# A decoder layer for 32 sequences: the feed forward follows the attention in one block, and the last batch's scores alternate between two bank pairs

## What was changed

Both pipelines stand in one block. The feed forward has no tiles of its own: it takes tiles of the attention's early stages that its last batch no longer needs, and their semaphores, whose counts go on from 32 (`base=B`). Each engine's program continues with `ffn.<engine>(..., head=False)`. What the feed forward does first for batch 0 is pulled into the attention's last steps as a "head": the loads of `o`, `x1b` and the weights, the moments, the normalisation and the turn of `on`, and ScalarE's table load. For the last batch, odd pairs of the exp scores go to `n_pair`, whose maxima are taken by then.

```diff
 class Step:
     def after(self, off, lag=0):
         n = self.t - off - lag + 1
-        return min(n, self.batches) if self.i is None else R * self.i + n
+        return self.base + (min(n, self.batches) if self.i is None else R * self.i + n)
...
+        busy = [BANK["turn_o0"], BANK["turn_o1"]]
+        free = [i for i in range(3) if i not in busy][0]
+        old.banks = [psum[1 + i] for i in range(3) if i != free] + [psum[1 + free]]
+        ffn = feed_forward(nc, w, psum, old, x1_dram, o_dram, wo, wr_t, wk_t, wv_t, out)
+        def in_turn(st, j, off):
+            return st.i is None and st.t - off == B - 1
+        def tiles_free(eng):
+            eng.wait_ge(o_set, B)
+            eng.wait_ge(q_lo, B)
+            eng.wait_ge(x1b_done, B)
+            eng.wait_ge(x1_out[(B - 1) % R], 16 * len(range((B - 1) % R, B, R)))
...
 # sync: step()
+                if st.i is None and st.t == B + 3:
+                    tiles_free(sp)
+                    ffn.sync(sp, head=True)
 # tensor: exp_scores()
-                if j > 0 or st.past(off):
+                if j > 0 and in_turn(st, j, off):
+                    pe.wait_ge(max_done[-1], B)
+                    if j > 1:
+                        pe.wait_ge(exp_done[j - 2], B)
+                elif j > 0 or st.past(off):
                     pe.wait_ge(exp_done[j - 1], st.after(off, int(j == 0)))
+                pair = n_pair if in_turn(st, j, off) and j % 2 else t_pair
 # tensor: end of attend()
+                if half == 1 and st.i is None and st.t - off == B - 1:
+                    pe.wait_ge(o_set, B)
+                    pe.wait_ge(v_done, B)
+                    pe.wait_ge(mT_done, B)
+                    ffn.tensor(pe, head=True)
 # tensor: after run_steps
+            pe.wait_ge(heads_done[0], B)
+            pe.wait_ge(heads_done[1], B)
+            ffn.tensor(pe, head=False)
 # scalar: exps()
+                if j == PAIRS - 1 and st.i is None and st.t - off == B - 1:
+                    tiles_free(act)
+                    ffn.scalar(act, head=True)
 # vector and gpsimd: step()
+                if st.i is None and st.t == B + 4:
+                    tiles_free(v)
+                    ffn.vector(v, head=True)
...
-    nc.all_engine_barrier()
-    nc.clear_and_free_semaphores(sems)
-    nc.all_engine_barrier()
...
+def feed_forward(nc, w, psum, old, x1_dram, o_dram, wo, wr_t, wk_t, wv_t, out):
+    o = old.x_sb
+    x1b = ring(old.sq[:].rearrange("p s i n -> p (s i n)"))
+    x2, y = (ring(late[:, i * R * ST * D:(i + 1) * R * ST * D]) for i in range(2))   # late is probs
+    wo_sb, wr, wk = (cut(weights, i * DC * D, DC, D) for i in range(3))              # weights is spec
+    on, onT, gelu, o2, centred, h = old.kv_cross, old.kv, old.bound, old.unit_q, old.sums, old.g_cross
+    v_bank, (r_bank, k_bank, on_bank), wo_bank, h_bank, scaled_bank = psum[0], old.banks, psum[4], psum[5], psum[6]
...
+        # sync, head
+            for b in range(R):
+                sp.wait_ge(old.o_out[b], 16)
+                sp.dma_start(o[:, b], rows_of(o_dram, b)).then_inc(o_in[b], 16)
+                sp.wait_ge(old.x1_out[b], 16)
+                sp.dma_start(x1b[:, b], rows_of(x1_dram, b)).then_inc(x1b_in[b], 16)
+                for to, source, done in HEAD_WEIGHTS[b]:
+                    sp.dma_start(to, source.rearrange("(c p) n -> p c n", p=P)).then_inc(done, 16)
+        # tensor, head
+            pe.wait_ge(on_done, B + 1)
+            turn(on_bank, on, on_turned)
+        # scalar, head
+            nc.scalar.preload_act_table_set("gelu_and_others")
+            normalise(Step(0, base=B), 0, 0, o[:, 0], on, on_done)
+        # vector, head
+            v.memset(hT[:, :, 0:2], 0.0).then_inc(pad_set, 1)
+            v.wait_ge(o_in[0], Step(0, base=B).dma_after(0))
+            row_stats(Step(0, base=B), 0, 0, o[:, 0])
+            row_moments(Step(0, base=B), 0, 0, on_done)
+        # gpsimd, head
+            inv_std(Step(0, base=B), 0, 0, on_done)
```

More of the change, by code:

```diff
@@ L1 @@
 from contextlib import ExitStack
+import math
 import numpy as np
@@ L60, with __init__ @@
 class Step:
-    def __init__(self, t, i=None, batches=B):
-        self.t, self.i, self.batches = t, i, batches
+    def __init__(self, t, i=None, batches=B, base=0):
+        self.t, self.i, self.batches, self.base = t, i, batches, base
     def live(self, off):
@@ L94, in in_registers, with run_steps @@
             eng.to_reg(value)
-def run_steps(eng, step, first, loop_first, loop_steps, end, batches=B):
+def run_steps(eng, step, first, loop_first, loop_steps, end, batches=B, base=0):
     for t in range(first, loop_first):
-        step(Step(t, batches=batches))
+        step(Step(t, batches=batches, base=base))
     with eng.Fori(0, loop_steps // R) as i:
         for j in range(R):
-            step(Step(loop_first + j, i, batches))
+            step(Step(loop_first + j, i, batches, base))
     for t in range(loop_first + loop_steps, end):
-        step(Step(t, batches=batches))
+        step(Step(t, batches=batches, base=base))
 def decoder_kernel(nc, x, ctx, attn_w, attn_b, wq, wk, wv, wo, rows, columns, wr_t, wk_t, wv_t, dft, idft, tri,
@@ L191, with decoder @@
 OFF = {name: off for off, name in PIECES}
-def attention(nc, w, psum, n_pair, t_pair, single, x, ctx, q_dram, k_dram, m_dram, x1_dram, o_dram):
+def decoder(nc, w, psum, n_pair, t_pair, single, x, ctx, q_dram, k_dram, m_dram, x1_dram, o_dram, wo, wr_t, wk_t, wv_t,
+            out):
     with ExitStack() as stack:
@@ L197, in sb @@
             return stack.enter_context(nc.sbuf_tensor(name, list(shape), dt))
[L199 removed]
         def sem(name):
[L202 to L203 removed]
+            return stack.enter_context(nc.semaphore(name))
         x_sb = sb("x_sb", [P, R, ST, D])
@@ L493, in _ @@
                 sp.wait_ge(q_out[r], n)
+            ffn.sync(sp, head=False)
         @block.tensor
@@ L649, in exp_scores @@
                         rows = side(c, 0, KROWS + MROWS)
-                        last = pe.matmul(t_pair[:, 512 * c + s * S:512 * c + (s + 1) * S],
+                        last = pe.matmul(pair[:, 512 * c + s * S:512 * c + (s + 1) * S],
                                          k_stack[rows, r, j, s * P:(s + 1) * P], q_stack[rows, r, j],
@@ L942, in _ @@
             run_steps(act, step, FIRST_STEP, LOOP_FIRST, LOOP_STEPS, END_STEP)
+            ffn.scalar(act, head=False)
         @block.vector
@@ L1193, in _ @@
             run_steps(v, step, 1, LOOP_FIRST, LOOP_STEPS, END_STEP)
+            ffn.vector(v, head=False)
         @block.gpsimd
@@ L1298, in step @@
             def step(st):
+                if st.i is None and st.t == B + 4:
+                    tiles_free(pool)
+                    ffn.gpsimd(pool, head=True)
                 add_heads(st, 0, 5)
@@ L1327, in _ @@
             run_steps(pool, step, FIRST_STEP, LOOP_FIRST, LOOP_STEPS, END_STEP)
-    nc.all_engine_barrier()
-    nc.clear_and_free_semaphores(sems)
-    nc.all_engine_barrier()
[L1336 to L1426, removed]
-        @block.tensor
-        def _(pe):
-            def turn(bank, source, done):
@@ new lines, in _, with rows, ring, cut @@
+            ffn.gpsimd(pool, head=False)
+def feed_forward(nc, w, psum, old, x1_dram, o_dram, wo, wr_t, wk_t, wv_t, out):
+    def rows(t):
+        return t[:].rearrange("p s n -> p (s n)")
+    def ring(t):
+        return t.rearrange("p (r s n) -> p r s n", r=R, s=ST)
+    def cut(t, first, *shape):
+        n = math.prod(shape)
+        names = "abc"[:len(shape)]
+        return t[:, first:first + n].rearrange(f"p ({' '.join(names)}) -> p {' '.join(names)}",
+                                               **dict(zip(names[1:], shape[1:])))
+    o = old.x_sb
+    x1b = ring(old.sq[:].rearrange("p s i n -> p (s i n)"))
+    late = old.probs[:].rearrange("p h s n -> p (h s n)")
+    x2, y = (ring(late[:, i * R * ST * D:(i + 1) * R * ST * D]) for i in range(2))
+    weights = old.spec[:].rearrange("p s i n -> p (s i n)")
+    wo_sb, wr, wk = (cut(weights, i * DC * D, DC, D) for i in range(3))
+    wv = cut(old.mag[:].rearrange("p s i n -> p (s i n)"), 0, DC, D)
+    hT = cut(old.inv[:].rearrange("p s i n -> p (s i n)"), 0, DC, S + 2)
+    on, onT, gelu, o2, centred, h = old.kv_cross, old.kv, old.bound, old.unit_q, old.sums, old.g_cross
+    diff, xr, xk, tanh, relu, gated = old.g_sb, old.h_sb, old.h2, old.x1, old.cT, old.x1b
+    k2 = cut(old.qT, 0, DC, S)
+    small = old.kv_odd[:].rearrange("p s n -> p (s n)")
+    stats = cut(small, 0, 3, ST, 6)
+    moments = cut(small, 36, 3, ST, 2)
+    guard = small[:, 48:51]
+    var_eps, rstd, neg_mean, shift = (cut(small, 52 + 6 * i, 3, ST) for i in range(4))
+    v_bank, (r_bank, k_bank, on_bank), wo_bank, h_bank, scaled_bank = psum[0], old.banks, psum[4], psum[5], psum[6]
+    wo_in, w_in, pad_set = old.aw_in[0], old.raw_in, old.buffers_set
+    WO_IN, W_IN, PAD_SET = 16 + 16, 16 * RAW_LOADS + 16 * 3, BUFFERS + 1
+    x1b_in, o_in, y_out = old.c_in, old.x_in, old.k_out
```

(203 more changed lines are left out.)

339 lines of the change are left out of this document (108 added, 231 removed).

## What the kernel has to compute

```python
def attn(x):      # bound spectra, summed over the sequence
    q, k, v = (unit_projection(x @ W.T + b) for W, b in ...)   # fft, magnitude 1, ifft
    return unbind(cumsum(bind(k, v), axis=1), q)

def xattn(Q, K):  # 16 heads of 16
    Qp, Kp = Q @ Wq + bq, K @ Wk + bk
    Vp = Kp @ Wv + bv
    O = Qh + softmax(Qh @ Kh.T / 4) @ Vh
    O = layernorm(O, g0, b0)
    O = O + gelu(O @ Wo + bo)
    return layernorm(O, g1, b1)

def ffn(x):
    x_prev = shift(x, 1)                       # zero at the first token
    xr = mu_r * x + (1 - mu_r) * x_prev        # xk likewise with mu_k
    return sigmoid(xr @ W_r.T) * (relu(xk @ W_k.T) ** 2 @ W_v.T)

x = x + attn(layernorm(x))
x = x + xattn(layernorm(x), ctx)
x = x + ffn(layernorm(x))
```

## The kernel as it stood

| | |
|---|---|
| median of 3 runs | 1222.59 us (1222.08 to 1222.78) |
| the profiled execution: time, span | 1222.45 us, 1220.1 us |
| PE busy | 1118.5 us, 92% |
| DVE busy | 1030.2 us, 84% |
| ACT busy | 907.2 us, 74% |
| POOL busy | 583.6 us, 48% |
| last product with V in the attention ends | 915.07 us |
| first matmul group of the feed forward (`f_on` turned) | 929.99 us |

### Its profile

One profiled execution on the slowest core, in us unless ns is written; L12 is line 12 of the kernel. 1 busy time (PEld: TensorE's weight loads), 2 busy tenths in 40 slices (PEclk: granted clock), 3 DMA queues, 4 the chain that ended last, 5 costly groups with the idle time before them and its releaser, 6 DMA issues. The chain is left out here.

```text
span 1220.1 us, 27874 instructions
## 1 busy us (share of the span) xinstructions
PE 1118.5 (92%) x8868; PEld 886.8 (73%) x8868; DVE 1030.2 (84%) x2333; ACT 907.2 (74%) x1479; POOL 583.6 (48%) x974
## 2 busy tenths in 40 slices
PE   4578999999999999999999999988773999999997
PEld 3466777777777777777777777775432788888886
DVE  6668999999999999999999999996502898898985
ACT  1555788988888888888888888885442676776764
POOL 4354445544455445554455445552102556565562
PEclk8878999999999999999999999998866999999999
DMA  4055677557765677657775677655303222323221
GB/s 128 18 130 116 148 161 171 134 135 160 158 164 126 150 158 164 143 127 161 157 173 125 143 158 161 149 119 138 69 12 121 70 87 94 103 78 103 91 82 44
DMA packets 135738, 150.42 MB, mean 123 GB/s; under 512 B 10112, under 2 KB 115072, under 8 KB 135680
## 3 DMA queue, kind: packets, MB, share of 16 engines
q1 hardware_dynamic: 135680, 149.70, 51.2%
HBM read 89.37 MB, written 60.29 MB: 123 GB/s over the span
## 5 line engine op out<-in xcount | busy, mean ns | idle before, releaser
L1025 DVE TENSOR_REDUCE neg_max<-n_pair 128x4 f32<-128x1024 f32 x256 | 311.8, 1218 | 34.0 <-PE n_pair L633 33.8
L734 ACT ACTIVATE probs<-t_pair 128x1024 f32<-128x1024 f32 x256 | 263.0, 1027 | 92.6 <-PE t_pair L650 73.0
L633 PE MATMUL n_pair<-k_stack,q_stack 48*128 48x256 f32 x1024 | 127.1, 326 | 17.1 <-DVE neg_max L1025 13.9
L650 PE MATMUL t_pair<-q_stack,k_stack 51*128 51x256 f32 x1024 | 122.9, 319 | 13.6 <-ACT probs L734 8.7
L668 PE MATMUL bank<-probs,v_sb 128*32 128x256 f32 x2048 | 134.1, 406 | 0.0
L633 PEld LDWEIGHTS n_pair<-k_stack,q_stack 48*128 48x128 f32 x1024 | 78.4, 187 | 59.4 <-issue 24.0
L1295 POOL TENSOR_TENSOR o_sb<-q_rows,heads 128x256 f32<-128x256 f32 x64 | 46.8, 732 | 143.9 <-DVE heads L1040 143.8
L565 PE MATMUL bank<-wf,hT 128*128 128x512 f32 x384 | 111.4, 429 | 4.4 <-DVE hT L1005 2.6
L650 PEld LDWEIGHTS t_pair<-q_stack,k_stack 51*128 51x128 f32 x1024 | 80.0, 192 | 48.1 <-issue 24.3
L1203 POOL TENSOR_TENSOR var_eps<-moments,eps_sb 128x2 f32<-128x2 f32 x64 | 14.4, 226 | 179.0 <-DVE moments L960 179.0
L668 PEld LDWEIGHTS bank<-probs,v_sb 128*32 128x32 f32 x2048 | 60.9, 115 | 49.8 <-issue 9.7
(11 more groups left out here) (167 smaller groups left out, 2953.3 us busy)
## 6 DMA issues: line engine op xcount, KB each, us to landing
k_scratch<-k_parts SPq DMA_DIRECT2D x32, 512.0 KB, 2.8
q_scratch<-q_parts SPq DMA_DIRECT2D x32, 512.0 KB, 3.3
k_stack<-k_scratch SPq DMA_DIRECT2D x64, 256.0 KB, 5.3
q_stack<-q_scratch SPq DMA_DIRECT2D x64, 256.0 KB, 6.5
x_sb<-in_x SPq DMA_DIRECT2D x32, 256.0 KB, 6.4
cT<-in_ctx SPq DMA_DIRECT2D x32, 256.0 KB, 7.0
k_stack<-k_scratch SPq DMA_DIRECT2D x64, 128.0 KB, 4.1
q_stack<-q_scratch SPq DMA_DIRECT2D x64, 128.0 KB, 7.1
```

Source lines behind the costliest of these rows:

```text
L633: last = pe.matmul(n_pair[:, 512 * c + s * S:512 * c + (s + 1) * S], q_stack[rows, r, j, s * P:(s + 1) * P], k_stack[rows, r, j], start=Tr ...
L650: last = pe.matmul(t_pair[:, 512 * c + s * S:512 * c + (s + 1) * S], k_stack[rows, r, j, s * P:(s + 1) * P], q_stack[rows, r, j], start=Tr ...
L734: act.activation(probs[:, 2 * (j % 4):2 * (j % 4) + 2].rearrange("p h s n -> p (h s n)"), t_pair[:], ACT.Exp, scale=SOFTMAX_SCALE).then_in ...
L1025: v.tensor_reduce(neg_max[:, st.slot(off), :, 2 * j:2 * j + 2].rearrange("p s c -> p c s"), n_pair[:].rearrange("p (c s n) -> p c s n", c= ...
```

## Expected

No engine's work bound the stretch changed; PE sets the feed forward's later pace. Gains of 14.75 + 1.9 - 0.3 = 16.3 us, plus half a microsecond to a microsecond for the clock, gave 1205.7 us, range 1202.5 to 1209.5.

## Timing with the edit

Run time went down by 1.7%.

The changed kernel takes 1201.55 us (median of 4 runs, 1200.10 to 1203.05) against 1222.68 us for the kernel before on the same chip; the ratio is 0.9829, with a 95% interval of 0.9810 to 0.9848. One of the four runs of the kernel before took 2100.34 us; the ratio leaves it out and compares the other three (median 1222.59 us). The change is faster by 1.7%, in the direction that was forecast, but 1 us under the predicted range (1202.5 to 1209.5).

The account below looks back on a forecast made before the run.

Parts of the forecast that it names:

- ScalarE's table load: Before the feed forward: the 1.28 us load falls where ScalarE waits for the 3.64 us product with V.
- direction: Whole kernel: chances 0.97 faster, 0.02 the same and 0.01 slower.
- tail: Attention's last batch: the second bank pair removes PE's waits for the exponential; last product with V 1.9 us earlier.
- join: From the attention's last heads to the feed forward's first Wo matmul: the 14.75 us between them go.
- filling: First steps of the feed forward: filling its pipeline should cost what it did.
- the steady part: Later feed forward: PE is full, 220.00 of 220 us, sets the pace, and its work is not changed.
- The feared slowdown by borrowed tiles and banks: Steady feed forward: 0.6 us more per batch over 32 batches would eat the gain, about 1225 us; chance of slower 0.01.
- half a microsecond to a microsecond for the clock: Start of the feed forward: PE's clock could come back earlier without the idle stretch, adding this much gain.
- the inserted turn: End of the attention: the turn of `on` on PE before the last heads' turn gives back about 0.3 us.

## Afterwards

### Why the direction was right and the size too small

Three stretches are judged here: the *tail*, in which the attention's last batch runs alone, from GpSimd's first step behind its last maxima to its last heads; the *join*, from those heads to TensorE's first matmul for Wo; and the *filling*, the first steps of the feed forward, read from its first to its last Wo bias matmul.

**The main cause.** The feed forward of batch 0 had been loaded, normalised and turned while the attention's last batch was still on its way, so TensorE's first Wo matmul followed the last heads after 0.10 us instead of 14.75 us. That is 14.65 of the 21.1 us by which the span got shorter. With one block and no barrier, but with those first steps left behind the attention, the kernel took 1215.74 us against 1201.55 us, and its join 12.23 us: the early start makes 12.1 us of the join, and the barrier with the clearing of semaphores only 2.5 us.

**Right: the join.** The prediction took the distance between the last heads and the first Wo matmul, 14.75 us, as removed whole. It was removed to 0.10 us. It also placed ScalarE's table load (1.28 us) in the wait for the product with V, where it fell.

**Right: the steady part.** The prediction left TensorE's pace in the full part of the feed forward unchanged. TensorE fills 220 of 220 us with 1174 matmuls, as before with 1175. The feared slowdown by borrowed tiles and banks did not come.

**Wrong: the filling "should cost what it did", with half a microsecond to a microsecond for the clock.** This is the term that was mis-sized most. The filling got 3.3 us shorter (first to last bias matmul 259.9 us before, 256.6 us after). Its first two steps are chains of waits with TensorE's product for Wo in them. That product took 3.62 and 3.25 us before, at a granted clock of mostly 0.50 (1.2 GHz), but 1.89 us each after, at 1.00 (2.4 GHz): 3.1 us. The two steps together took 15.00 us before and 11.86 us after, from bias matmul to bias matmul, so nearly all of the gain lies there. Before, TensorE had been idle for 13 us ahead of them; now it is busy up to the join. Two runs separate this from the other explanation, that early data made the filling shorter. The kernel before with 18 matmuls that nothing reads put into the idle time, so late data and a full clock, took 256.4 us from first to last bias matmul; the changed kernel with TensorE held idle for 15 us, so early data and a low clock, took 260.1 us. Ten such matmuls were not enough: 3.06 us of idle time followed them and the product took 3.62 us again. The numbers for this term stood in the trace of before: its third product had 1.89 us, and the difference to the first two is 1.73 + 1.36 us.

The Trainium skill, "TensorE: Matmul & The Clock Gate", Part 1 (The HAM clock gate), says that half rate is the default state and that activity releases it. At the join this case's traces agree: 0.50 and 3.62 us behind the idle time, 1.00 and 1.89 us behind the 18 unread matmuls. In the attention's tail they do not agree so simply: in the kernel before, TensorE was busy for 10.69 of the 12 us from 893 to 905 us, and the granted clock was 0.50 all the while.

**Mis-sized: the tail of the attention.** The prediction had 1.9 us from alternating the last batch's scores between two bank pairs, less 0.3 us because the turn of the feed forward's first rows stands on TensorE before the turn of the last heads: 1.6 us. It was 2.7 us (34.70 to 32.00 us). The product with V started 2.6 us earlier once the 0.5 us from ahead of the tail is taken off, and the inserted turn cost nothing: from the end of that product to the end of the heads it took 2.39 us before and 2.37 us after. Of the wait that the prediction took as gone, part stayed: ahead of the last scores TensorE waited for an exponential for 1.17 and 1.18 us before, and for 1.04 and 0.29 us after. From the start of the first of the last four exponentials to the start of the fourth it took 5.6 us before (906.02 to 911.61) and 3.2 us after (905.29 to 908.50). The prediction does not split its 1.9 us, so which part of it was short cannot be said.

**The sum.** Forecast 14.75 + 1.6 + about 0.6 = 16.9 us; in the traces 14.65 + 2.7 + 3.3 + 0.5 = 21.15 us. The range ended 1 us short. With 3.3 us for the filling the same sum gives about 1202.9 us, and with 2.7 us for the tail as well about 1201.8 us. The range was narrow also because the time ahead of the join differs from run to run together with the clock: the kernel before alone ran from 1221.12 to 1227.13 us in one set of 15 runs, and the six runs above 1224.5 us had a mean granted clock of 0.944 to 0.947, the other nine 0.951 to 0.955.

**What stays open.** The second bank pair alone, put on the kernel before, gave 8.2 us by the ratio (1215.32 against 1223.74 us). The changed kernel with one pair again took 1205.50 us against 1201.55, so there it is worth 4.0 us by the medians, 2.6 us by the two kernels' ratios to the kernel before, and 2.8 us in the tails of the two traces. In the trace of the kernel before with the second pair, the tail was 5.9 us shorter than without it, the clock was at 1.00 from about 900 us on, and the product with V took 2.1 instead of 3.64 us. Whether two pairs make the clock rise earlier, or its timing fell well in those runs, is not settled. For the first speaks that all four of these runs had a mean granted clock of 0.956 to 0.960, and the 15 runs of the kernel before beside them 0.944 to 0.955. Against it speak the other kernels with two pairs: the one with the early start undone had the clock back at about 899 us too, but the changed kernel only at 905 us and the one with TensorE held back at about 908 us.

### What to carry to other kernels

Where one pipeline empties and the next fills, measure from the last result of the one to the first limiting matmul of the next, and split it. Here, of 14.75 us, the barrier with the clearing was 2.5, the way of the last rows to DRAM 3.5, and the loads, moments and first normalisation 8.8, so a barrier removed without an early start would have brought little. Then look at the granted clock on both sides of the hole: where the filling is a chain with matmuls in it, closing the hole can also turn their half-clock durations into full-clock ones, and the full-clock duration stands a few steps later in the same trace. A wait that leaves TensorE idle can be bridged by matmuls that nothing reads if they reach nearly to its end: here ten of them, with 3.06 us of idle time behind, brought nothing, and 18, with 0.56 us behind, shortened the filling by 3.5 us, of which 1.4 us reached the median.

### What the runs showed of the hardware that was not expected

- After ten matmuls that nothing reads, put into the idle time of the kernel before, the granted clock was up at 0.91 over four microseconds, and 3.06 us of idle time later it was 0.51; with 18 and 0.56 us of idle time it stayed at 0.99 over the eight microseconds from 932 us.
- In the changed kernel the clock stayed up through thin work (PE busy 9.41 of 15 us, 910 to 925 us, granted 0.94). It fell at about 925.5 us, behind eight microseconds with PE busy for 3.80, and was then at 0.51 in a stretch where PE was busy for 2.86 of 3 us:

```profile
910.00:925.00 15.00, 9.41 (x62) 6.32 (x54) 8.37 (x33) 8.80 (x16) 5.27 (x15) 0.94 0.23 72
926.00:929.00 3.00, 2.86 (x8) 2.31 (x8) 2.96 (x9) 0.64 (x2) 1.80 (x5) 0.51 0.05 15
```

  That dip made the third Wo product 3.06 us and cost nearly nothing: the step to the next bias matmul took 8.47 us, against 8.62 us before with the clock up.
- The same code in the attention's last batch, with two bank pairs, took between 28.8 and 32.8 us in four kernels, the less the earlier the clock was back: 28.8 and 29.3 us with the clock back at about 899 us, 32.0 us at 905 us, 32.8 us at about 908 us. The Trainium skill, "TensorE: Matmul & The Clock Gate", Part 1, says that the cost of a cold start varies between runs of one kernel; the 6 us spread of the kernel before would fit that, and no run here isolates it.
